# GAT stage of a GPS layer: expert halves over all 32 chunks, seven columns of each picked by TensorE

### Which function is being tuned?

```python
h = (x_flat @ W_gat).reshape(M, HEADS, NUM_EXPERTS)          # 4 heads x 4
a_src = (h * att_src).sum(-1); a_dst = (h * att_dst).sum(-1)
e = leaky_relu(a_src[src] + a_dst[dst], negative_slope=0.2)
e_max = segment_max(e, dst); ee = exp(e - e_max[dst])
denom = segment_sum(ee, dst)
alpha = ee / (denom[dst] + 1e-16)
agg = segment_sum(h[src] * alpha[:, :, None], dst).reshape(M, 16) + b_gat
scores = _layernorm(agg, ...).reshape(M, HEADS, NUM_EXPERTS).mean(1)
topk_s, topk_i = top_k(scores, 2); w = softmax(topk_s, axis=-1)
for ei in range(NUM_EXPERTS):
    g = where(topk_i == ei, w, 0.0).sum(-1)
    hh = gelu(x @ W1[ei] + b1[ei])                            # 256 -> 512
    out = out + g[..., None] * (hh @ W2[ei] + b2[ei])         # 512 -> 256
```

### What was edited?

Seven columns of every chunk are picked (224 in all, 216 before), so every chunk has 25 gathers (800 in all, 808 before). The work of the experts is cut into 112 halves, each half of an `up` (four of the eight blocks) or a part of a `down` (four tiles, then three), in the old order; chunk k has halves 3.5k to 3.5(k+1), three or four of them. On VectorE the one-hots of chunk k+1 are made ahead of chunk k, and outputs of `down` parts that stand ahead of the first `up` half of a chunk are read out ahead of these; when a chunk has only `down` parts, as chunk 31 has with four, all of its outputs come ahead of it. ScalarE's exponential of a chunk comes after the first half if that is an `up`, and first otherwise.

```diff
@@ -1682,9 +1682,20 @@
 LOW = 9
 LB = 1 << (LOW - 7)
 HIGH = -(-NT // LB)
-PICKS = [6 if k < XU else 12 for k in range(NG)]
+PICKS = [7] * NG
 PICKED = [sum(PICKS[:k]) for k in range(NG + 1)]
 PMAX = max(PICKS)
+HALVES = [(kind, s - kind, part) for s in range(XU + 1) for kind in range(2) for part in range(2) if 0 <= s - kind < XU]
+
+
+def halves_of(k):
+
+    return HALVES[k * len(HALVES) // NG:(k + 1) * len(HALVES) // NG]
+
+
+def rows_done(k):
+
+    return [s for kind, s, part in halves_of(k) if kind == 1 and part == 1]
 
 
 class Picker:
@@ -1714,11 +1725,7 @@
 
     def columns(self, v):
 
-        both = []
-        for k0, k1 in ((0, XU), (XU, NG)):
-            part = v[:, k0 * GC:k1 * GC].rearrange("p (k c) -> p k c", c=GC)[:, :, GC - PICKS[k0]:GC]
-            both.append((part, slice(PICKED[k0], PICKED[k1]), PICKS[k0]))
-        return both
+        return v.rearrange("p (k c) -> p k c", c=GC)[:, :, GC - PMAX:GC]
 
     def keep_lows(self, sp):
 
@@ -1740,11 +1747,10 @@
 
         V, pg = self.nc.vector, self.pg
         ch = Chain(dve, self.split_steps)
-        for part, at, x in self.columns(pg.order):
-            view = lambda t: t[:, at].rearrange("p (k c) -> p k c", c=x)
-            ch.add(V.tensor_single_scalar(view(self.low_i), part, (1 << LOW) - 1, op=ALU.bitwise_and))
-            ch.add(V.tensor_single_scalar(view(self.high_i), part, LOW, op=ALU.logical_shift_right))
-        ch.wait()
+        part = self.columns(pg.order[:, :])
+        view = lambda t: t[:, :].rearrange("p (k c) -> p k c", c=PMAX)
+        ch.add(V.tensor_single_scalar(view(self.high_i), part, LOW, op=ALU.logical_shift_right))
+        ch(V.tensor_single_scalar(view(self.low_i), part, (1 << LOW) - 1, op=ALU.bitwise_and))
         ch(V.tensor_copy(self.low[:, :], self.low_i[:, :]))
         dve.sem_inc(self.low_ready, 1)
         ch.add(V.tensor_copy(self.high[:, :], self.high_i[:, :]))
@@ -1855,6 +1861,10 @@
         picker = Picker(pg, sb, banks)
         CHUNK_STEPS = 11 + ROW
 
+        def down_tiles(part):
+
+            return range(part * 4, ST if part else 4)
+
         def gathers(k):
 
             return sum(GC - PICKS[n] for n in range(k % 2, k + 1, 2))
@@ -1872,9 +1882,9 @@
                     sp.wait_ge(scaled_ready, k + 1)
                     sp.dma_start(pg.sums_d.rearrange("(p c) k -> p c k", p=P)[:, k * GC:(k + 1) * GC, :],
                                  scaled[k % 2][:, :, :]).then_inc(stored[k % 2], 16)
-                    if 1 <= k <= XU:
-                        i, e = divmod(k - 1, EXPERTS)
-                        sp.wait_ge(yp_out, k * ST)
+                    for s in rows_done(k):
+                        i, e = divmod(s, EXPERTS)
+                        sp.wait_ge(yp_out, (s + 1) * ST)
                         sp.dma_start(node_rows(pg.y_d[e], i), y[e % 2][:, :, :]).then_inc(y_stored[e % 2], 16)
                 for b in range(2):
                     sp.wait_ge(stored[b], 16 * (NG // 2))
@@ -1908,33 +1918,39 @@
                     act.wait_ge(exp_in, k + 1)
                     nc.scalar.activation(powers[:, :, :], powers[:, :, :], ACT.Exp).then_inc(exp_out, 1)
 
-                for k in range(XU):
+                def hidden(k, part):
                     i, e = divmod(k, EXPERTS)
-                    if i == 0:
+                    if i == 0 and part == 0:
                         act.wait_ge(w_ready[e], 64)
-                    if k >= 2:
+                    if k >= 2 and part == 0:
                         act.wait_ge(yp_ready, (k - 1) * ST)
-                    for n in range(UN):
+                    for n in range(part * UN // 2, (part + 1) * UN // 2):
                         f, h = n // 2, n % 2
                         act.wait_ge(hp_ready, k * UN + n + 1)
                         nc.scalar.activation(hT[e % 2][:, f, h * HN:(h + 1) * HN], hp[n % 4][:, :], ACT.Gelu,
                                              bias=b1[:, e, f:f + 1]).then_inc(hidden_out, 1)
-                        if n == UN // 2 - 1:
+                    if e == 0 and part == 1 and i + 1 < STEPS:
+                        load_xT(i + 1)
+
+                for k in range(NG):
+                    work = halves_of(k)
+                    if work[0][0] == 1:
+                        exponents(k)
+                    for n, (kind, s, part) in enumerate(work):
+                        if kind == 0:
+                            hidden(s, part)
+                        if n == 0 and kind == 0:
                             exponents(k)
-                    if e == 0 and i + 1 < STEPS:
-                        load_xT(i + 1)
-                for k in range(XU, NG):
-                    exponents(k)
 
             @block.tensor
             def _(pe):
-                def up(k):
+                def up(k, part):
                     i, e = divmod(k, EXPERTS)
-                    if i == 0:
+                    if i == 0 and part == 0:
                         pe.wait_ge(w_ready[e], 64)
-                    if e == 0:
+                    if e == 0 and part == 0:
                         pe.wait_ge(xT_ready, i * 16 + 16)
-                    for n in range(UN):
+                    for n in range(part * UN // 2, (part + 1) * UN // 2):
                         f, h = n // 2, n % 2
                         if k * UN + n >= 4:
                             pe.wait_ge(hidden_out, k * UN + n - 3)
@@ -1943,10 +1959,11 @@
                                                     xT[i % 2][:, c, h * HN:(h + 1) * HN], start=(c == 0), stop=(c == KC - 1))
                         last.then_inc(hp_ready, 1)
 
-                def down(k):
+                def down(k, part):
                     e = k % EXPERTS
-                    pe.wait_ge(hidden_out, k * UN + UN)
-                    for j in range(ST):
+                    if part == 0:
+                        pe.wait_ge(hidden_out, k * UN + UN)
+                    for j in down_tiles(part):
                         if k * ST + j >= 2:
                             pe.wait_ge(yp_out, k * ST + j - 1)
                         for f in range(FC):
@@ -1958,10 +1975,11 @@
                 hands.tensor(pe, 0, HEADS)
                 picker.products(pe, 0)
                 for k in range(NG):
-                    if k < XU:
-                        up(k)
-                    if 1 <= k <= XU:
-                        down(k - 1)
+                    for kind, s, part in halves_of(k):
+                        if kind == 0:
+                            up(s, part)
+                        else:
+                            down(s, part)
                     if k + 1 < NG:
                         picker.products(pe, k + 1)
 
@@ -2027,11 +2045,11 @@
                     dve.sem_inc(scaled_ready, 1)
                     assert ch.n == CHUNK_STEPS, ch.n
 
-                def outputs(k):
+                def outputs(k, part):
                     e = k % EXPERTS
-                    if k >= 2:
+                    if k >= 2 and part == 0:
                         dve.wait_ge(y_stored[k % 2], (k // 2) * 16)
-                    for j in range(ST):
+                    for j in down_tiles(part):
                         dve.wait_ge(yp_ready, k * ST + j + 1)
                         V.tensor_tensor(out=y[e % 2][:, j, :], in0=yp[(k * ST + j) % 2][:, :], in1=b2[:, e, :],
                                         op=ALU.add).then_inc(yp_out, 1)
@@ -2045,11 +2063,16 @@
                 for e in range(EXPERTS):
                     dve.wait_ge(w_ready[e], 64)
                 for k in range(NG):
-                    chunk(k)
+                    work = halves_of(k)
+                    lead = [kind for kind, s, part in work].index(0) if any(kind == 0 for kind, s, part in work) else len(work)
+                    for kind, s, part in work[:lead]:
+                        outputs(s, part)
                     if k + 1 < NG:
                         picker.hots(dve, k + 1)
-                    if 1 <= k <= XU:
-                        outputs(k - 1)
+                    chunk(k)
+                    for kind, s, part in work[lead:]:
+                        if kind == 1:
+                            outputs(s, part)
                     if k + 1 < NG:
                         picker.pick(dve, k + 1, got[(k + 1) % 2])
                 ch = Chain(dve, steps, DEST_STEPS + NG * CHUNK_STEPS)
```

### Where does the old version spend its time?

One profiled execution on the slowest core, in us unless ns is written; L12 is line 12 of the kernel. 1 busy time (PEld: TensorE's weight loads), 2 busy tenths in 40 slices (PEclk: granted clock), 3 DMA queues, 4 the chain that ended last, 5 costly groups with the idle time before them and its releaser, 6 DMA issues. The chain is left out here.

```text
span 2954.4 us, 36637 instructions
## 1 busy us (share of the span) xinstructions
PE 2297.1 (78%) x12940; PEld 1844.3 (62%) x12945; DVE 1847.1 (63%) x3944; ACT 875.4 (30%) x1370; POOL 1787.6 (61%) x1732
## 2 busy tenths in 40 slices
PE   5878999999999999957935289999999999975300
PEld 4657788788887778843425266677667766765300
DVE  4527888888888888545156555555555555556477
ACT  2433444444444444415312022222222222210000
POOL 2147777777777777740003577777777777774510
PEclk9989999999999999978965589999999999997555
DMA  8345555555555545520136522323222332221618
GB/s 179 140 149 163 170 160 166 169 167 160 164 163 152 161 148 157 169 80 26 62 113 203 167 60 55 73 67 73 68 60 67 73 67 60 61 65 39 242 49 289
DMA packets 263950, 358.83 MB, mean 121 GB/s; under 512 B 70005, under 2 KB 205922, under 8 KB 263478
## 3 DMA queue, kind: packets, MB, share of 16 engines
q1 hardware_dynamic: 153478, 216.21, 22.2%
q0 software_dynamic: 66624, 111.87, 15.8%
q10 hardware_dynamic: 43632, 27.92, 3.5%
HBM read 269.25 MB, written 86.59 MB: 120 GB/s over the span
## 5 line engine op out<-in xcount | busy, mean ns | idle before, releaser
L1133 POOL DMA_INDIRECT e_xg<-xb_d,src_i x784 | 843.8, 1076 | 267.3 <-issue 242.8
L1890 POOL DMA_INDIRECT a_got<-table_d,order x808 | 788.5, 976 | 264.8 <-issue 245.6
L1263 PE MATMUL e_pre<-e_w_edge,e_eaT 128*128 128x256 f32 x1568 | 399.1, 400 | 62.6 <-DVE e_msg L1193 59.5
L1953 PE MATMUL a_yp<-a_w,a_hT 128*128 128x256 f32 x1568 | 363.4, 391 | 71.4 <-DVE a_y L2036 71.4
L1267 PE MATMUL e_part<-e_hot,e_msg 128*128 128x128 f32 x3136 | 391.5, 276 | 25.9 <-ACT e_msg L1159 24.6
L1267 PEld LDWEIGHTS e_part<-e_hot,e_msg 128*128 128x128 f32 x3136 | 373.9, 192 | 36.9 <-ACT e_msg L1159 31.6
L1953 PEld LDWEIGHTS a_yp<-a_w,a_hT 128*128 128x128 f32 x1568 | 304.6, 196 | 134.1 <-DVE a_y L2036 82.6
L1263 PEld LDWEIGHTS e_pre<-e_w_edge,e_eaT 128*128 128x128 f32 x1568 | 302.2, 202 | 114.9 <-issue 75.4
L1942 PE MATMUL a_hp<-a_xT,a_w 128*128 128x448 f32 x896 | 342.1, 540 | 0.0
L1920 ACT ACTIVATE a_hT<-a_hp,a_b 128x448 f32<-128x448 f32 x224 | 133.7, 635 | 642.0 <-PE a_hp L1942 641.7
L1193 DVE TENSOR_TENSOR e_msg<-e_pre,e_xg 128x1024 f32<-128x1024 f32 x196 | 231.7, 1217 | 100.5 <-PE e_pre L1263 57.4
(11 more groups left out here) (381 smaller groups left out, 2964.0 us busy)
## 6 DMA issues: line engine op xcount, KB each, us to landing
e_ea<-edge_attr SPq DMA_DIRECT2D x97, 512.0 KB
y_d<-a_y SPq DMA_DIRECT2D x28, 896.0 KB, 4.5
c_y<-y_d SPq DMA_DIRECT2D x28, 896.0 KB, 10.7
a_got<-table_d,order POOLq DMA_INDIRECT x808
e_xg<-xb_d,src_i POOLq DMA_INDIRECT x784
sums_d<-a_scaled SPq DMA_DIRECT2D x32, 384.0 KB
a_lows<-low_d SPq DMA_DIRECT2D x28, 384.0 KB
xn_d<-n_xn SPq DMA_DIRECT2D x7, 896.0 KB, 7.9
```

Of the source, the lines that this page charges most:

```text
L1133: pool.indirect_dma_start(out=xg[g % XG][:, t, :], out_offset=None, in_=pg.xb_d, in_offset=bass.IndirectOffsetOnAxis(ap=pg.src_i[:, g, t:t ...
L1263: last = nc.tensor.matmul(pre[q // 2][:, q % 2 * 2 + t, :], eaT[g % 2][:, 2 * q + t, :], w_edge[:, :], start=True, stop=True)
L1890: pool.indirect_dma_start(out=got[k % 2][:, t, :], out_offset=None, in_=pg.table_d, in_offset=bass.IndirectOffsetOnAxis(ap=pg.order[:, k * ...
L1953: last = nc.tensor.matmul(yp[(k * ST + j) % 2][:, :], hT[e % 2][:, f, j * P:(j + 1) * P], w2[:, e, f, :], start=(f == 0), stop=(f == FC - 1))
```

### How long did it take before?

| | |
|---|---|
| median of 3 runs | 2948.55 us (2947.6 to 2960.54) |
| profiled execution, its time and its span | 2956.12 us, 2954.4 us |
| PE busy | 2297.1 us (78%) |
| DVE busy | 1847.1 us (63%) |
| POOL busy | 1787.6 us (61%) |
| ACT busy | 875.4 us (30%) |
| gathers of the GAT stage (POOL) | 808, 788.5 us busy, 245.6 us idle before them put down to issue |

### Did it help?

About level: a run takes 0.46% less time than it did.

The changed kernel takes 2939.33 us (median of 8 runs, 2934.38 to 2944.02) against 2953.68 us for the kernel before (8 runs): ratio 0.9954, 95% interval 0.9941 to 0.9967. It is faster, by 14 us where 38 were forecast. The profiled execution has a span of 2938.2 us.

The account below looks back on a forecast made before the run. GpSimd's gathers, 1.255 us each, were taken to set the pace. Chunk 31's gathers landing 53 us before its old start, less about 10 us for output tiles and 5 for y stores, gave -38 us: 2911 us, range 2890 to 2944.

Parts of the forecast that it names:

- Gathers set the pace before: Steady chunks, kernel before: GpSimd issues gathers at 1.255 us each, 32.6 us per chunk of 26, and VectorE waits for them.
- The last gathers land near 2687 us: End of the stage: with 25 gathers everywhere, chunk 31's land near 2687 us, 53 us before its start in the kernel before.
- TensorE and VectorE keep up with 31.4 us: Condition for steady chunks: the two engines need 30.6 us a chunk by estimate, waits included, so they keep up with 31.4.
- the forecast's 28.6: TensorE's work per chunk with experts spread out: 21.5 us of experts and 7.1 us for seven picks.
- 14 output tiles: End of the stage: chunk 31 comes behind 14 output tiles of 1.73 us each, taking about 10 us off the gain.
- two y stores: Behind chunk 31: two y stores take 5 us off the gain.
- The strongest way to slower: Waits with outputs and hots ahead of the chunk make a 33.5 us period, about 2978 us; slower had chance 0.08.

### Why was the prediction right in direction and wrong in size?

The main cause, outright: the GAT stage of the changed kernel is paced by TensorE's chain at 32.0 us a chunk, and no longer by GpSimd's gathers, at 31.3 us. With 300 of its 800 gathers left out the kernel took 2939.93 us, as with all of them (2939.33 us). The forecast of 38 us had counted on the gathers setting the pace, with the chunks close behind them; instead the chunks fell 0.7 us further behind with each chunk, and the lag of about 21 us at the end is most of the 24 us that the forecast was off.

1. "Gathers set the pace before" was right. A chunk took 32.7 us, 26 gathers take 32.6, and 27 chunks waited for gathers, 83.2 us in all.

2. "The last gathers land near 2687 us" was right: the last starts at 2683.1 us. In the kernel before, the last started at 2710.5 us; 3.6 of these 27 us come from the earlier begin of the stage.

3. "TensorE and VectorE keep up with 31.4 us, at 30.6 us by estimate" was the step that failed. Measured over eight chunks it is 256 us, 32.0 a chunk, over the 31.3 us of the gathers. Between 1960 and 2215 us TensorE is busy 232.85 of 255 us, 29.2 us a chunk against the forecast's 28.6; and idle 22.2 us, 2.8 us a chunk against 2.0. In two of eight chunks TensorE waits 5.2 to 5.7 us for VectorE to read out output tiles, because the one-hots and the whole chunk come first, and the matmuls after that wait start at a granted clock of 0.50, so that five output tiles took 11.66 us there and 8.90 us elsewhere. The slow matmuls cost 2.8 us in one chunk of eight, 1.8 us in another (10.68 us for five tiles) and 1.7 us in a third, behind a wait of 3.36 us for VectorE to empty the banks of the picks. That is 0.8 us a chunk, enough for the 0.6 by which the busy time was too small; the estimate had allowed for waits and not for what follows them. In three of eight chunks TensorE waits 1.7 us more for ScalarE, of which 1.28 us is the table load between exponential and GELU. With two output tiles in each PSUM bank, so that TensorE can work on while VectorE is busy, the kernel took 2922.66 us, 32.5 us below the kernel before (2955.16 us among the same runs) and near the 38 of the forecast; with 300 gathers left out as well it took 2883.16 us.

4. Why 0.7 us a chunk costs so much: it adds up. The gathers went on at their own pace, since GpSimd waited only 1.5 us in all for free buffers. Chunk 1 started 2.9 us after its last gather had ended, chunk 30 21.9 us after; in the kernel before it was about 1.5 us for chunks 1 to 27, each of which waited for its gathers. Chunk 31 stands behind 14 output tiles (21.8 us), which put it 12.1 us further behind its gathers; the forecast had about 10 for that, so this term was right. It started at 2718.0 us where 2697 was forecast, and the 21 us between them are in the main this lag.

5. The sum, by the two profiled executions: the last chunk started 22.1 us earlier (2740.1 to 2718.0), 3.6 of them because the stage began earlier (1665.1 to 1661.5), where 43 were forecast. The two y stores behind it give 5 us back, as forecast. That leaves 17.1 us at the start of the next stage; the spans of the two executions differ by 16.2 us, the medians of the runs by 14.

6. The strongest way to slower was that waits, with outputs and one-hots ahead of the chunk, make a period of 33.5 us and the kernel take about 2978 us. It was half right: such waits did make the period, at 32.0 us, but one-hots ahead of the chunk are a gain. With them behind the chunk the kernel took 2953.08 us, no better than the kernel before (ratio 0.9993, 0.9984 to 1.0003). VectorE makes them in the 2.2 us in which the chunk would otherwise wait for its exponential behind ScalarE's GELUs. So spreading and equal picks without this order gave nothing that was measured, though the last four chunks had taken 143 us before.

On the clock the Trainium skill, "TensorE: Matmul & The Clock Gate", section "A second HAM failure mode: psum-queue depth-cycling", says that a TensorE which idles between groups of matmuls while PSUM buffers come round loses clock and pays for coming back to speed. This trace agrees for the long waits: the clock is 0.50 after the 5.25 us wait and 1.00 again within 8 us. For short waits it agrees only in part: in the kernel with two tiles in a bank and fewer gathers the clock stays at 1.00 after a wait of 2.15 us and is 0.50 for 3.4 us after one of 1.97 us, and in the kernel before, between 1850 and 2545 us, it fell behind 5 of 19 waits for output tiles of 1.5 to 2.7 us. On the table load the Trainium skill, "ScalarE: Activation LUTs", section "What ACT_TABLE_LOAD costs", gives about 1283 ns for the load; the trace has 1.28 us.

What stays open: what the equal picks and the spread experts would each do alone, which no run took apart; how much of the 17 us of two tiles in a bank comes from fewer VectorE instructions; and why the clock fell behind some waits of about 2 us and not behind others.

### What carries over to other kernels?

When an engine is taken to set the pace, look how far behind it the next chain is: here 0.8 us of slack a chunk in the estimate became minus 0.7 us, which over 30 chunks adds up to most of the 24 us that the forecast lacks. A gain that is counted in gathers ends where TensorE's chain begins. Price a wait of TensorE with the matmuls after it, not by its length alone, and give it enough PSUM to work through what VectorE does in one go. Leaving out part of the supposed bottleneck's work is a cheap test of whether it is one.

### What was not expected of the hardware?

After a wait of 5.25 us TensorE's granted clock was 0.50 for the next 4 us and 0.75 for 4 more, though over eight chunks it is busy 91% of the time (232.85 of 255 us). Behind waits of about 2 us such a stretch came only sometimes. Work placed ahead of a dependent chain (2.5 us of one-hots) made the whole some 12 to 14 us faster, since another engine's queue had left a gap of 2.2 us there.
